# A transformer layer on eight cores: another order of work in the front, on TensorE, ScalarE and VectorE

### Which function is being tuned?

```python
n = layernorm(x)
K, Q, V = n @ Wk, n @ Wq, n @ Wv
scores = where(causal, Q @ K.T / sqrt(1024), -inf)
x = x + softmax(scores) @ V
n = layernorm(x)
s = max(max(abs(n), -1), 1e-6) / 127          # per row
q = clip(round(n / s), -128, 127)             # int8
x = x + (q @ weight_q.T) * s * weight_scale + bias
```

### What does the change do?

TensorE: the block of dummy matmuls ahead of the first transposes has 75 instead of 85, and shorter blocks follow. The values of tile 0 from parts 0 and 1 of Wv come ahead of the transposes of tile 1, each part by itself; those of tile 1 come ahead of the transposes of tile 2; tiles 0 and 1 with parts 2 and 3 come behind these, and then all four parts of tile 2; the transposes of tile 3 move ahead of part 4. ScalarE copies out the transposes of tiles 4 and 5 too (NTA = 6), with the casts of the values between the copies in pairs and the 1/sqrt of tile 5 behind the copy of tile 4. VectorE therefore takes statistics and normalizes tiles 0 to 6 without a copy between them.

```diff
@@ -27,6 +27,7 @@
 FPT = 4
 NX = 6
 NT0 = 4
+NTA = 6
 
 
 ORDER = [t for z in range(NT // 2) for t in (NT - 1 - z, z)]
@@ -319,8 +320,8 @@
             def transposes(t):
                 te.wait_ge(sem["s_xn"], t + 1)
 
-                wait(te, "s_xnT0", min(t - 1, NT0))
-                wait(te, "s_xnT", t - 1 - NT0)
+                wait(te, "s_xnT0", min(t - 1, NTA))
+                wait(te, "s_xnT", t - 1 - NTA)
                 for c in range(KC):
                     ins = te.transpose(psT(t % 2)[:, c * 128:(c + 1) * 128],
                                        xnbuf[t % 3][:, c * 128:(c + 1) * 128], ident[:])
@@ -378,19 +379,24 @@
                         ins.then_inc(sem["s_grp"], 1)
 
             te.wait_ge(sem["d_ident"], 16)
-            idle_turns(85)
+            idle_turns(75)
             transposes(0)
-            idle_turns(25)
+            idle_turns(16)
+            first_values(0, 0, (0,))
+            idle_turns(18)
+            first_values(0, 1, (0,))
             transposes(1)
-            first_values(0, 0, (0, 1))
-            first_values(0, 1, (0, 1))
+            idle_turns(15)
+            first_values(0, 0, (1,))
+            first_values(0, 1, (1,))
+            idle_turns(8)
             transposes(2)
-            first_values(0, 0, (2,))
-            first_values(0, 1, (2,))
-            first_values(0, 2, (0, 1, 2))
-            first_values(0, 3, (0, 1, 2))
+            first_values(0, 2, (0, 1))
+            first_values(0, 3, (0, 1))
+            for q in range(4):
+                first_values(0, q, (2,))
+            transposes(3)
             first_values(1, 0, (0, 1, 2))
-            transposes(3)
             first_values(1, 1, (0, 1, 2))
             for q in range(4):
                 first_values(0, q, (3,))
@@ -401,7 +407,10 @@
             transposes(4)
             first_values(1, 3, (2, 3))
             for t in range(NT0, NT):
-                te.wait_ge(sem["s_xnT"], t + 1 - NT0)
+                if t < NTA:
+                    te.wait_ge(sem["s_xnT0"], t + 1)
+                else:
+                    te.wait_ge(sem["s_xnT"], t + 1 - NTA)
                 group(2 * t)
                 if t + 1 < NT:
                     transposes(t + 1)
@@ -538,13 +547,9 @@
 
 
 
-            for t in range(NT0 + 1):
+            for t in range(NT):
                 stats(t)
-                normalize(t)
-            copy_out(NT0)
-            for t in range(NT0 + 1, NT):
-                stats(t)
-                if t > NT0 + 1:
+                if t > NTA:
                     copy_out(t - 1)
                 normalize(t)
             copy_out(NT - 1)
@@ -711,17 +716,20 @@
                        psBF[:].rearrange("p (q c u) -> p q c u", q=2, u=128)[:, t % 2]
                        ).then_inc(sem["s_xnT0"], 1)
 
-            for t in range(NT0 - 1):
+            for t in range(NT0):
                 rstd(t)
-                copy_out(t)
-            rstd(NT0 - 1)
-            copy_values(range(NT0 - 1))
+                if t < NT0 - 1:
+                    copy_out(t)
+            copy_values((0, 1))
             copy_out(NT0 - 1)
-            copy_values((NT0 - 1,))
+            copy_values((2, 3))
             rstd(NT0)
-            copy_values(range(NT0, 2 * NT0))
-
+            copy_values((4, 5))
+            copy_out(NT0)
             rstd(NT0 + 1)
+            copy_values((6, 7))
+            copy_out(NT0 + 1)
+
             rstd(NT0 + 2)
             for t in range(NT0, NT):
                 copy_values((2 * t, 2 * t + 1))
```

### What did one profiled run look like?

How to read it: one execution, slowest core, us unless ns; L and a number is a source line. 1 busy time by engine, 2 the same in 40 slices (tenths; PEclk the granted TensorE clock), 3 DMA queues, 4 the chain that set the end, 5 groups by cost and what they waited for, 6 DMA issues and landing times.

```text
span 350.7 us, 5501 instructions; the slowest of 8 cores (348.8 to 350.7 us)
## 1 busy us (share of the span) xinstructions
PE 331.4 (94%) x1725; PEld 162.3 (46%) x1758; DVE 202.9 (58%) x371; ACT 111.5 (32%) x212; POOL 84.6 (24%) x52
## 2 busy tenths in 40 slices
PE   6789899999999999999999999999999999999783
PEld 6544355554444444444444444444445444444241
DVE  1625786740444443422444478777868878787863
ACT  2334344432000000220365244344454344343530
POOL 5006000001000000000202045553435534335552
PEclk9899999999999999999999999999999999999899
DMA  5999999932500000070233146865547686836224
GB/s 128 233 190 291 224 234 230 156 125 83 158 0 3 0 0 2 0 179 6 40 80 95 36 108 162 199 161 134 142 117 172 172 166 149 157 94 164 57 104 172
DMA packets 44732, 43.16 MB, mean 123 GB/s; under 512 B 34080, under 2 KB 34080, under 8 KB 44704
## 3 DMA queue, kind: packets, MB, share of 16 engines
q1 hardware_dynamic: 40336, 34.41, 37.6%
q0 software_dynamic: 4368, 8.39, 13.6%
HBM read 31.52 MB, written 8.39 MB: 114 GB/s over the span
## 4 chain that ended last, share of the span: by engine, by line
PE 85%; DVE 4%; DMA 4%; issue 3%; POOL 1%; ACT 1%; DVEq 0%; SPq 0%; POOLq 0%; ACTq 0%
PE psF L341 24%; PE psF L443 17%; PE psF L459 16%; PE psBF L472 11%; PE psBF L426 8%; PE psF L375 4%; PE psF L355 3%; DMA xbuf<-x 3%; PE psBF L325 2%; POOL outf L307 1%; DMA y<-outf 1%; DVE st L627 1%; DVE st L520 1%; ACT xnT L710 1%; DVE st L603 1%
## 5 line engine op out<-in xcount | busy, mean ns | idle before, releaser
L300 POOL TENSOR_TENSOR x1b<-x,bb_sb 128x1024 f32<-128x1024 f32 x15 | 35.3, 2354 | 163.7 <-DVE x L595 163.7
L443 PE MATMUL psF<-xnT,QT 128*128 128x512 bf16 (+3 forms) x311 | 60.8, 346 | 0.5
L459 PE MATMUL psF<-Vt,AT_sb 128*128 128x512 bf16 x270 | 60.9, 379 | 0.2
L472 PE MATMUL psBF<-wqt_sb,xqT 128*128 128x512 bf16 x234 | 54.8, 386 | 2.8 <-DVE t L620 2.6
L747 ACT ACTIVATE A_sb<-psF,st 128x1024 bf16<-128x1024 f32 (+7 forms) x24 | 20.5, 859 | 84.4 <-DVE st L564 79.0
L443 PEld LDWEIGHTS psF<-xnT,QT 128*128 128x128 bf16 x320 | 30.3, 98 | 30.5
L341 PE MATMUL psF<-wv_sb,xnT 128*128 128x512 bf16 x186 | 43.1, 379 | 0.7 <-DVE xnT L534 0.2
L459 PEld LDWEIGHTS psF<-Vt,AT_sb 128*128 128x128 bf16 x272 | 26.0, 98 | 29.5 <-issue 0.3
L472 PEld LDWEIGHTS psBF<-wqt_sb,xqT 128*128 128x128 bf16 x240 | 23.6, 99 | 31.4 <-issue 4.1
L307 POOL TENSOR_TENSOR outf<-t,x1b 128x1024 f32<-128x1024 f32 x13 | 30.6, 2355 | 16.8 <-DVE t L620 16.8
L595 DVE SCALAR_TENSOR_TENSOR x<-psF,st,xr 128x512 f32<-128x512 f32 x32 | 23.3, 747 | 17.9 <-PE psF L459 17.6
(11 more groups left out here) (61 smaller groups left out, 300.6 us busy)
## 6 DMA issues: line engine op xcount, KB each, us to landing
xbuf<-x SPq DMA_DIRECT2D x16, 512.0 KB, 8.8
xr<-x SPq DMA_DIRECT2D x16, 512.0 KB, 4.4
y<-outf SPq DMA_DIRECT2D x15, 512.0 KB, 3.4
wv_sb<-wv POOLq DMA_DIRECT2D x8, 256.0 KB, 15.8
wqT_sb<-wqT POOLq DMA_DIRECT2D x4, 512.0 KB, 25.2
wkT_sb<-wkT POOLq DMA_DIRECT2D x4, 512.0 KB, 28.8
wqt_sb<-wqt POOLq DMA_DIRECT2D x1, 2048.0 KB, 9.7
wsb_sb<-wsb SPq DMA_DIRECT2D x1, 512.0 KB, 5.2
```

The source lines that it names most:

```text
L300: g.tensor_add(x1b_of(h)[:], x1[h % 2][:], bb[:]).then_inc(sem["s_x1b"], 1)
L443: ins = te.matmul(psS[k][:, b:b + n], QT[:, kc * S + ti * 128: kc * S + (ti + 1) * 128], xnT[:, c0:c0 + n], start=(kc == 0), stop=(kc == K ...
L459: ins = te.matmul(psMM[:, sl * 512:(sl + 1) * 512], AT_sb[h % 2][:, jj, :], Vt[:, jj * D + sl * 512: jj * D + (sl + 1) * 512], start=(jj = ...
L472: ins = te.matmul(psFF[:, sl * 512:(sl + 1) * 512], xqT_of(j)[:, kc, :], wqt[:, kc * D + sl * 512: kc * D + (sl + 1) * 512], start=(kc == ...
```

### How long did it take before?

| what | value |
|---|---|
| time, median of 3 | 352.61 us (352.4 to 354.41) |
| the profiled execution's own time | 352.25 us |
| its span (slowest core; others from 348.8) | 350.7 us |
| granted TensorE clock, mean of the 8 cores | 0.989 to 0.998 |
| PE busy | 331.4 us, 94% of the span |
| DVE busy | 202.9 us, 58% |
| ACT busy | 111.5 us, 32% |
| chain that ended last, by engine | PE 85%, DVE 4%, DMA 4%, issue 3% |
| a part of Wv, issue to landing, median | 15.8 us |
| a tile of x, issue to landing, median | 8.8 us |

### What did the forecast say?

Tile 4's landing at 26.51 us was taken as the bound: 2.4 us from its earlier group plus 1.29 us for tile 5 made 3.7 us, less 0.1 us for a denser ScalarE queue; forecast 349.0 us, range 347.6 to 351.4 us.

### Did it help?

New time over old: 0.9894, so faster.

The changed kernel took 348.99 us (median of 4, 348.85 to 349.55) against 352.75 us before (median of 4): a ratio of 0.9894, 95% interval [0.9868, 0.9919], 3.76 us less. The profiled execution took 349.55 us with a span of 347.9 us (352.25 and 350.7 us before). All times here are of executions in the fast state; the few slow ones, in which cores of one die ran at a lower granted clock, are left out.

What follows compares the result with a forecast made beforehand.

Steps and rivals of the forecast that it cites:

- The clock falls to 0.66 in 15 to 20 us and costs 1.9 us; dummy blocks should hold it.: TensorE, 15 to 20 us: first matmuls and transposes cost roughly 1.9 us over full clock; dummy matmuls should hold it.
- The matmuls and transposes named: TensorE's first ones between 15 and 20 us, after idle stretches of 1.54 and 0.82 us; six matmuls take 2.72 us.
- The wait of 1.29 us for tile 5 goes with VectorE's copy of tile 4.: TensorE's 1.29 us wait for normalized tile 5 goes, since VectorE no longer copies tile 4 before taking up tile 5.
- Tile 4's arrival is the bound, and its first full group starts near 31.7 us, 2.4 us earlier.: Tile 4's statistics start at 26.51 us; some 5.2 us later its group starts, near 31.7 instead of 34.12 us.
- The sum.: Front of the kernel: 2.4 us for tile 4 plus 1.29 us for tile 5, 0.1 us given back by ScalarE.
- the first term: Tile 4's first full group on TensorE starts 2.4 us earlier, near 31.7 us instead of 34.12 us.
- the second too small: The second term: TensorE's 1.29 us wait for the normalized tile 5 goes.
- the way to a slower end: TensorE waits for a late part of Wv, clock falls longer: some 2 us net loss, 354.5 us; over 1% slower: 0.06.

### Why was the prediction right, and where its sizes were off?

The change made the kernel 3.76 us faster (352.75 to 348.99 us, ratio 0.9894). The main cause is the new order on TensorE: with that order alone, VectorE and ScalarE as before, the kernel took 350.57 us, 0.78% less, about three quarters of the gain. With the copies of tiles 4 and 5 on ScalarE alone it took 352.46 us, 0.21% less. The stages behind the front, from the first matmul of Wm on, took 269 to 270 us on the slowest core of every kernel profiled, so what the front wins arrives at the end.

Four kernels that lead from before to after split this further; all four have plain copies in place of the transposing transfers behind the front, which changed nothing (352.74 us without any other change). Dummy blocks in the gaps of the old order, which keep TensorE at full clock, brought 351.28 us (1.46 us less); the copies of tiles 4 and 5 on ScalarE, on top of these, 350.17 us (1.11 us less); the values moved earlier, on top of both, 349.15 us (1.02 us less). That makes 3.59 us, of which the order has 2.48 us, and more than half of that is the clock. The 95% intervals of neighbouring steps overlap, so the sizes are rough.

- **"The clock falls to 0.66 in 15 to 20 us and costs 1.9 us; dummy blocks should hold it."** Right in mechanism; the 1.9 us were too many. In 2-us steps the clock was 0.5 of full, 1.2 of 2.4 GHz, on two of eight cores before and on none after. With the short dummy blocks taken out of the changed kernel, seven cores fell and it took 351.17 us, 2.2 us more. The matmuls and transposes named took 1.5 us more than at full clock (2.72 us against 1.46, 0.83 against 0.61). What the prediction missed is that the page showed a core that falls, while six did not: before, tile 4's first full group started at 33.0 us on the six others and at 34.1 us on the two, so falling cost 1.1 us there (1.3 and 1.4 us in two more kernels with the old order and no short blocks). It pays at the end because the time is that of the slowest core: in each of the four kernels profiled without short blocks some cores fell (2, 3, 5 and 7 of eight), in the six with them none.
- **"The wait of 1.29 us for tile 5 goes with VectorE's copy of tile 4."** Right and undersized. The stretch from tile 4's first full group to the first matmul of Wm (Wq Wk^T, the stage behind the values) took 48.1 to 48.2 us with that copy on VectorE and 46.4 us without, on the mean of the cores of every kernel profiled: 1.75 us, since shorter gaps behind that wait went too. But 0.1 us was allowed for what ScalarE gives back, and the runs show 0.3 to 0.4 us: TensorE waits 0.49 to 0.59 us for the copy on ScalarE, 0.18 us for that on VectorE. Where the clock held, the copies took 1.11 us off (351.28 to 350.17 us). Alone they gave 0.2% with an interval that just takes in none (ratio 0.9979 [0.9957, 1.0001]); in the profiled execution five cores fell to half clock.
- **"Tile 4's arrival is the bound, and its first full group starts near 31.7 us, 2.4 us earlier."** By the trace the bound was named rightly for the slowest core: TensorE now waits there, first 0.49 us for the normalized tile and then 0.49 us for its copy. The first of these waits is seen on five of the eight cores, the second on all. The start was set too early. It was 32.7 us on the mean of the cores and 33.8 us on the slowest, against 33.25 and 34.1 us before: 0.6 and 0.3 us earlier, not 2.4 us. This is the mis-sized term. The prediction let tile 4's x land at 26.5 us as before; it landed at 27.07 us on the mean and at 28.3 us on the slowest core, where its load was issued only at 23.2 us, when a part of Wv had landed. From the landing to the group it took 5.48 us there and 5.6 us on the mean, not 5.2 us. With the load issued 2.2 us earlier on the mean, x landed 0.5 us earlier on the mean and the time stayed (349.18 us), so that tile 4's arrival bounds the time is not confirmed by it.
- **The sum.** The predicted 3.6 us (2.4 and 1.29 less 0.1) met the measured 3.76 us partly by luck: the first term was too large, the second too small. In the two profiled executions the slowest core gained 0.34 us up to tile 4's group and 1.77 us from there to Wm, and the time 2.7 us; the other 0.6 us lie behind Wm and are not explained. The timed medians differ by 3.76 us, since the profiled execution of before was one of the quicker of its kernel (352.25 us) and that of after the slowest of its four (349.55 us).
- **"A part of Wv lands later than its new use, TensorE stands still and the clock falls"**, the way to a slower end. The first half came true: TensorE waited 0.7 to 0.8 us for a part of Wv on three cores, but the clock stayed at 1.00 on them. With the dummy blocks out, the slowest core was one that waited 1.05 us for a part of Wv and fell to half clock; it also waited 1.25 us for a copy before and after that, so the part of Wv is not shown to be the cause.

How many cores fall was seen only in the profiled executions, one of each kernel. The copies of tiles 4 and 5 were not tried one at a time. And why the timed ones of before spread more (352.4 to 354.41 us) than those of after is not shown.

### What carries over to other kernels?

A kernel on several cores ends with its slowest core, so look at the granted clock of every core, not of the one on the page: a short stretch at half clock on some of them sets the time. Filling TensorE's waits with small dummy matmuls is cheap and won 1.5 us here without moving any work; moving real work forward won 1.0 us more, and half of the cores then waited for the next tile. And an engine that works in order should not have a copy that waits for TensorE ahead of work whose input is already there: taking it out won 1.75 us on TensorE, of which the slower copy on the other engine gave 0.3 to 0.4 us back.

### What did the runs show of the hardware?

- The granted clock fell to half behind idle stretches of TensorE of 1.54 and 0.82 us on the core shown of before, with transposes and the first matmuls of tile 0 between. The length of one idle stretch does not decide it: in the same execution core 3 stood still for 2.26 us at the same place and kept full clock:

```profile
14.63 0.61 PE L325 MATMUL psBF<-ident_sb,xnbuf 128*128 128x128 bf16 x8 [2.26 <-DVE xnbuf L529]
...
16.48 1.45 PE L375 MATMUL psF<-wv_sb,xnT 128*128 128x512 bf16 x6 [0.82 <-ACT xnT L710]
```

- The values that the change places there did not hold the clock by themselves (seven cores fell without the dummy blocks); blocks of 8 to 50 small matmuls did, on all eight cores of each of the six kernels profiled with them.
- The Trainium skill (TensorE: Matmul & The Clock Gate, "What's actually happening") says that a monitor sets the clock by how busy the array has recently been. These runs agree: with the same real work in the same order, no core fell with the gaps filled and three did without.
- The copy of 128 x 1024 transposes out of PSUM took 1.01 us on ScalarE and 0.67 to 0.69 us on VectorE. The Trainium skill (VectorE: DVE Perf Modes, "The TRN2 errata — SBUF-src ops pay a fixed extra latency per instruction") gives ScalarE 172 cycles plus the number of elements per row over a speed-up factor at 1.2 GHz for such a copy. With 1024 elements and no speed-up that is 1.0 us by our estimate; the trace agrees.
- With the DMA engines full (share 1.03 to 1.10 on the eight cores in 20 to 25 us), an issue 2.2 us earlier on the mean brought a tile of x in only 0.5 us earlier on the mean.
